# Layer 0 scores from per-head queries and keys in quarters of the array

## The edit

Queries and keys are kept apart, two heads to a tile of 128 rows: of eight tiles per half, the even ones hold queries and the odd ones keys. A score product then uses 64 rows and 64 columns of the array, and goes to one of two banks by the head's parity; two banks are claimed as a pair, and both are reported when the pair is full. The layout of the probabilities and the maxima follows. The folding of query and key weights at the start is gone (that of the stored keys stays); the loads change with it.

```diff
-                for t in range(NT):
-                    o = claim(("rough", a, t))
...
-                    for h in range(HH):
-                        if t == 0:
-                            pe.wait_ge(sem["q16_made"], up("q16_made", HH * a + h + 1))
                         for w in range(2):
-                            mm = pe.matmul(o[SEG * w:SEG * (w + 1), SEG * h:SEG * (h + 1)], q16[:, h, k:k + SEG],
-                                           hT16[:, k:k + SEG], start=False, stop=(h == HH - 1), skip_group_check=True)
-                    mm.then_inc(sem["rough_made"], 1)
+                for y in range(2):
+                    pair = [claim(("rough", a, 2 * y + r)) for r in range(2)]
...
+                    for c in range(CH):
+                        if y == 0:
+                            pe.wait_ge(sem["q16_made"], up("q16_made", HH * a + 2 * c + 2))
+                        for t in range(2):
+                            for r in range(2):
+                                rows = slice(DH0 * r, DH0 * (r + 1))
+                                for w in range(2):
+                                    k = P * (2 * y + t) + SEG * w
+                                    n = 2 * c + t
+                                    mm = pe.matmul(pair[r][SEG * w:SEG * (w + 1), SEG * n:SEG * (n + 1)], q16[rows, 2 * c, k:k + SEG],
+                                                   q16[rows, 2 * c + 1, k:k + SEG], start=False, stop=(n == HH - 1), skip_group_check=True)
+                                if n == HH - 1:
+                                    mm.then_inc(sem["rough_made"], 1)
...
-                    for t in range(NT):
-                        o = claim(("scores", a, t))
-                        for w in range(2):
-                            k = P * t + SEG * w
-                            pe.matmul(o[SEG * w:SEG * (w + 1), :].rearrange("p (h q) -> p h q", h=HH), neg[0:MROW + 2, :],
-                                      QS8[0:MROW + 2, :, k:k + SEG], start=True, stop=False, skip_group_check=True)
-                        for w in range(2):
-                            k = P * t + SEG * w
-                            mm = pe.matmul(o[SEG * w:SEG * (w + 1), :].rearrange("p (h q) -> p h q", h=HH), hT[:, k:k + SEG],
-                                           q32[:, :, k:k + SEG], start=False, stop=True, skip_group_check=True)
-                        mm.then_inc(sem["scores_made"], 1)
+                    pe.wait_ge(sem["q_copied"], up("q_copied", HH * (a + 1)))
+                    for y in range(2):
+                        pair = [claim(("scores", a, 2 * y + r)) for r in range(2)]
+                        for r, o in enumerate(pair):
+                            for w in range(2):
+                                pe.matmul(o[SEG * w:SEG * (w + 1), :].rearrange("p (c t q) -> p c t q", c=CH, t=2), neg[0:MROW + 2, :],
+                                          rows8[:, :, r, y, :, w, :], start=True, stop=False, skip_group_check=True)
+                        for c in range(CH):
+                            for t in range(2):
+                                for r in range(2):
+                                    rows = slice(DH0 * r, DH0 * (r + 1))
+                                    for w in range(2):
+                                        k = P * (2 * y + t) + SEG * w
+                                        n = 2 * c + t
+                                        mm = pe.matmul(pair[r][SEG * w:SEG * (w + 1), SEG * n:SEG * (n + 1)], q32[rows, 2 * c + 1, k:k + SEG],
+                                                       q32[rows, 2 * c, k:k + SEG], start=False, stop=True, skip_group_check=True)
+                                    if n == HH - 1:
+                                        mm.then_inc(sem["scores_made"], 1)
...
-            pe.wait_ge(s_scaled, 1)
-            fold_heads(range(HH))
...
-            fold_heads(range(HH, H))
...
-            load("wkT", place["wkT"], "keys")
-            load("gbc", place["gbc"], "keys")
             sp.dma_start(xin[:, :, :], x_d[0].rearrange("(t p) d -> p t d", p=P)).then_inc(sem["x_loaded"], 16)
+            load("small", small[:, :], "small")
+            load("wqk0", place["wqk0"], "qk_first")
             load("wqT", place["wqT"], "fold")
-            load("small", small[:, :], "small")
             load("pmkT", place["pmkT"], "fold")
+            load("wqk1", place["wqk1"], "qk_second")
```

More of the change, by code:

```diff
@@ L276, in build @@
         loads = {name: ctx.enter_context(nc.semaphore(f"loaded_{name}"))
-                 for name in ("keys", "fold", "small", "masks", "wv", "wg", "wu", "selw", "layer0", "mask1", "w1", "qk1", "layer1")}
-        s_scaled = ctx.enter_context(nc.semaphore("keys_scaled"))
+                 for name in ("qk_first", "qk_second", "fold", "small", "masks", "wv", "wg", "wu", "selw", "layer0", "mask1", "w1", "qk1", "layer1")}
         s_folded = ctx.enter_context(nc.semaphore("folded_weights_made"))
-        s_upper = ctx.enter_context(nc.semaphore("folded_weights_rounded"))
-        s_kept = ctx.enter_context(nc.semaphore("folded_weights_kept"))
+        s_upper = ctx.enter_context(nc.semaphore("query_key_weights_rounded"))
+        s_kept = ctx.enter_context(nc.semaphore("query_key_weights_kept"))
         s_const = ctx.enter_context(nc.semaphore("constants_converted"))
@@ L340, in build, with probs @@
         v = big[:, 6144:8192].rearrange("p (t n) -> p t n", t=NT)
-        PT = big[:, 8192:10240].rearrange("p (t h q) -> p t h q", t=NT, h=HH)
+        PT = big[:, 8192:10240].rearrange("p (u n q) -> p u n q", u=NT, n=HH)
+        def probs(rows, t, h):
+            return PT[rows, 2 * (t // 2) + h % 2, 2 * (h // 2) + t % 2, :]
         v1 = big[:, 6144:8192].rearrange("p (t h c) -> p t h c", t=NT, h=H)
@@ L402, in build @@
         x_d, out_d = ins["x"], out
-        staged = [("wkT", 0), ("wqT", 1024), ("gbc", 2048), ("pmkT", 2176), ("mask0", 2432), ("selpm", 2496)]
+        staged = [("mask0", 2432), ("selpm", 2496), ("wqT", 6144), ("pmkT", 7168), ("wqk0", 8192), ("wqk1", 9216)]
         place = {name: big[0:ins[name].shape[0], at:at + ins[name].shape[1]] for name, at in staged}
@@ L416, in blocks @@
             return place[name].rearrange("p (a b) -> p a b", a=n)
-        fold = [2, 6, 3, 7, 4, 5]
+        fold = [5, 6]
         assert [plan[0, job][0] for job in ["xT", "hT"] + [("q", 0, h) for h in range(HH)]] == [0, 1, 2, 3, 4, 5, 6, 0, 1, 2]
@@ L589, in rough0 @@
                 mm.then_inc(sem["rough_pm_made"], 1)
-                for t in range(NT):
-                    o = claim(("rough", a, t))
-                    for w in range(2):
-                        pe.matmul(o[SEG * w:SEG * (w + 1), :].rearrange("p (h k) -> p h k", h=HH), identb[:, SEG * w:SEG * (w + 1)],
-                                  mask0[:, :].rearrange("p (o k) -> p o k", o=1).broadcast_to([P, HH, SEG]),
-                                  start=True, stop=False, skip_group_check=True)
-                    for h in range(HH):
-                        if t == 0:
-                            pe.wait_ge(sem["q16_made"], up("q16_made", HH * a + h + 1))
-                        for w in range(2):
-                            k = P * t + SEG * w
-                            mm = pe.matmul(o[SEG * w:SEG * (w + 1), SEG * h:SEG * (h + 1)], q16[:, h, k:k + SEG],
-                                           hT16[:, k:k + SEG], start=False, stop=(h == HH - 1), skip_group_check=True)
-                    mm.then_inc(sem["rough_made"], 1)
+                for y in range(2):
+                    pair = [claim(("rough", a, 2 * y + r)) for r in range(2)]
+                    for o in pair:
+                        for w in range(2):
+                            pe.matmul(o[SEG * w:SEG * (w + 1), :].rearrange("p (h k) -> p h k", h=HH), identb[:, SEG * w:SEG * (w + 1)],
+                                      mask0[:, :].rearrange("p (o k) -> p o k", o=1).broadcast_to([P, HH, SEG]),
+                                      start=True, stop=False, skip_group_check=True)
+                    for c in range(CH):
[11 more added lines that the diff above has]
+                                    mm.then_inc(sem["rough_made"], 1)
@@ L668, in _ @@
                 rows = slice(r, r + DH0)
-                mm = pe.matmul(banks[:, fold[4 + h % 2], PM * c:PM * (c + 1)], place["wqT"][rows, P * c:P * c + P],
+                mm = pe.matmul(banks[:, fold[h % 2], PM * c:PM * (c + 1)], place["wqT"][rows, P * c:P * c + P],
                                place["pmkT"][rows, PM * h:PM * (h + 1)], start=True, stop=True)
             mm.then_inc(s_folded, 1)
-            fold_heads(range(HH, H))
             pe.wait_ge(loads["small"], 16)
@@ L676, in _ @@
             for h in range(HH):
-                pe.wait_ge(s_kept, min(max(2, h + 1), 6))
+                pe.wait_ge(s_kept, 2 if h < 3 else 4)
                 queries(first, claim_first, 0, range(h, h + 1))
@@ L744, in weighted_values0 @@
```

(56 more changed lines are left out.)

## The program it belongs to

```python
h = rmsnorm(x, gamma)
q, k, v = jnp.split(h @ w_qkv, 3, axis=-1)          # 16 heads x 64
q, k, v = (fold(q), fold(k), fold(v))               # windows of 64 tokens
k = jnp.concatenate([pmk, k], axis=3)
v = jnp.concatenate([pmv, v], axis=3)
sim = jnp.einsum('bwhid,bwhjd->bwhij', q, k) * DIM_HEAD ** (-0.5)
attn = softmax(jnp.where(mask, sim, -jnp.inf))
out = jnp.einsum('bwhij,bwhjd->bwhid', attn, v)     # then @ w_out
```

## Where the time went without the edit

| what | value |
|---|---|
| median of three runs | 1213.82 us |
| profiled execution, its own time | 1208.44 us |
| its span | 1206.4 us |
| TensorE matmul busy | 1110.3 us (92%), 12753 instructions |
| VectorE, ScalarE, GpSimd busy | 771.0, 566.8, 256.4 us |
| chain that ended last, TensorE's share | 65% |
| mean granted TensorE clock | 0.986 |

### Profiler output for the unedited kernel

The page is one execution under the profiler, slowest core; times in us unless marked ns, Lnnn a source line. Parts: engine busy times, 40 slices in busy tenths (PEclk is TensorE's granted clock), DMA queues, the critical chain, the costliest instruction groups (busy, mean ns, idle before and its releaser), DMA issues.

```text
span 1206.4 us, 30850 instructions
## 1 busy us (share of the span) xinstructions
PE 1110.3 (92%) x12753; PEld 768.3 (64%) x12848; DVE 771.0 (64%) x1821; ACT 566.8 (47%) x1033; POOL 256.4 (21%) x568
## 2 busy tenths in 40 slices
PE   6898989999899989999899998999989999899887
PEld 5477746777477764867557774577736776476653
DVE  7756775567764676646865577556766557753572
ACT  4434465253643547335454446534465353643235
POOL 1211043110421014120250203411043110412013
PEclk9899999999999999999999999999999999999898
DMA  7000300003000220003010030000310003000120
GB/s 267 20 4 2 93 26 19 3 19 77 25 20 3 69 39 12 21 2 93 17 29 3 2 93 24 21 3 3 93 25 19 4 20 75 15 20 4 61 46 11
DMA packets 34655, 42.27 MB, mean 35 GB/s; under 512 B 3562, under 2 KB 29298, under 8 KB 34482
## 3 DMA queue, kind: packets, MB, share of 16 engines
q1 hardware_dynamic: 34516, 40.30, 12.5%
HBM read 25.08 MB, written 15.20 MB: 33 GB/s over the span
## 4 chain that ended last, share of the span: by engine, by line
PE 65%; DVE 18%; DMA 6%; ACT 5%; issue 5%; POOL 1%; SPq 1%; DVEq 0%; POOLq 0%; ACTq 0%
PE banks L561 11%; PE banks L545 7%; DVE mx L1566 6%; PE banks L546 6%; PE banks L547 6%; PE banks L910 5%; PE banks L765 4%; PE banks L882 4%; PE banks L554 4%; PE banks L894 3%; DMA KS<-scratch 3%; PE banks L744 3%; ACT big L1128 2%; DMA scratch<-big 2%; PE banks L879 2%
## 5 line engine op out<-in xcount | busy, mean ns | idle before, releaser
L1566 DVE TENSOR_REDUCE mx<-banks 128x1 f32<-128x384 f32 (+3 forms) x352 | 206.0, 633 | 85.5 <-PE banks L882 84.5
L1128 ACT ACTIVATE big<-banks 128x512 f32<-128x512 f32 (+1 forms) x352 | 176.6, 560 | 111.9 <-PE banks L894 110.4
L1206 POOL TENSOR_SCALAR_AFFINE_SELECT big<-big 128x128 f32<-128x128 f32 (+2 forms) x352 | 123.5, 351 | 436.6 <-ACT big L1128 426.6
L957 ACT ACTIVATE big<-banks 128x512 f32<-128x512 f32 x192 | 114.5, 598 | 141.3 <-PE banks L547 128.1
L1187 POOL TENSOR_SCALAR_AFFINE_SELECT big<-big 64x512 f32<-64x512 f32 x128 | 83.9, 656 | 331.6 <-ACT big L1045 317.4
L882 PE MATMUL banks<-KS,QS 96*128 96x384 bf16 (+3 forms) x512 | 118.9, 301 | 13.1 <-DMA KS<-scratch 5.9
L894 PE MATMUL banks<-QS,KS 98*128 98x256 bf16 (+3 forms) x512 | 113.2, 302 | 4.1 <-DMA QS<-mrows 3.8
L910 PE MATMUL banks<-big 128*32 128x512 f32 (+3 forms) x1024 | 96.6, 455 | 10.9 <-POOL big L1206 10.9
L1030 ACT ACTIVATE act<-banks 128x512 f32<-128x512 f32 x64 | 38.4, 601 | 142.6 <-PE banks L547 142.0
L1444 DVE SCALAR_TENSOR_TENSOR glu<-act,banks 128x512 f32<-128x512 f32 x64 | 43.8, 684 | 79.2 <-ACT act L1030 77.1
L1460 DVE TENSOR_TENSOR oT<-banks,spread 128x512 f32<-128x512 f32 x64 | 42.7, 689 | 80.2 <-PE banks L561 47.2
(11 more groups left out here) (238 smaller groups left out, 2172.5 us busy)
## 6 DMA issues: line engine op xcount, KB each, us to landing
scratch<-big SPq DMA_DIRECT2D x16, 384.0 KB, 2.9
QS<-scratch SPq DMA_DIRECT2D x32, 192.0 KB, 3.9
KS<-scratch SPq DMA_DIRECT2D x32, 192.0 KB, 4.6
scratch<-big SPq DMA_DIRECT2D x16, 256.0 KB, 2.5
xin<-in_x SPq DMA_DIRECT2D x8, 256.0 KB, 2.8
x<-in_x SPq DMA_DIRECT2D x8, 256.0 KB, 3.0
scratch<-big SPq DMA_DIRECT2D x16, 128.0 KB, 2.0
out<-hn SPq DMA_DIRECT2D x8, 256.0 KB, 2.4
```

The costliest lines, as they stand in the source:

```text
L957: scalar.activation(dst, src, ACT.Copy).then_inc(sem[done], 1)
L1128: scalar.activation(ring[:, m % RING, 0:w * k], bank(b, ("scores1", m))[:, 0:w * k], ACT.Exp)\
L1206: pool.affine_select(out=block_, in_=block_, compare_op=ALU.is_ge, fill=0.0, base=0, pattern=[[0, k], [1, P]], channel_multiplier=-1).then ...
L1566: dve.reduce_max(mx1[:, 0, t, h0:h0 + k], bank(b, ("rough1", slot))[:, 0:w * k].rearrange("p (h k) -> p h k", h=k), AX)\
```

## Expected

TensorE, busy 92% of the span, was taken to set the pace. Exact scores 7 us, rough scores 2.4 and start 4, about 13 us off 1213.8, gave 1200 us, 8 in 10 between 1185 and 1210.

## On the chip

The edit saved 0.84% of the run time.

The changed kernel takes 1200.85 us (median of six runs, 1197.52 to 1204.21), the kernel before 1211.33 us (six runs, 1207.32 to 1214.14). The ratio is 0.9916, with a 95% interval of 0.9894 to 0.9938: about 10 us faster.

What follows compares the result with a forecast made beforehand.

Steps and rivals of the forecast that it cites:

- TensorE saves 1.4 us per half in the exact scores: Exact scores of each half on TensorE: 64 products of 64 by 64 take about 3.0 us, 1.4 less, 22 over 16 halves.
- the eight products for the maxima: Within the exact scores' stage on TensorE: four concurrent pairs, about 0.22 us each, counted in its about 3.0 us.
- The masks keep most of it: Ahead of the sums: GpSimd's eight masks take 6.15 us in a row, so most of the exact scores' saving is lost.
- A first half keeps 0.7 us, a second 0.2: Exact scores' gain left after mask slack of 1.02 and 0.49 us and masks beginning 0.3 later; 7 us over eight sequences.
- The rough scores give 0.15 us per half, 2.4 in all: Rough scores of each half: same count of products, a guessed gain of 0.15 us per half, 2.4 us in all.
- The start gives 4 us: First sequence's chain: both query and key weight folds (2.06 us each) and VectorE's key scaling go, about 4 us off.
- Without the masks' cap it would be nearer 1186 us: Whole kernel: if GpSimd's masks did not hold back the exact scores' gain, the time would be nearer 1186 us.

## Looking back

### Why the prediction was right in its total and its mechanism, and wrong in how the gain is made up

The kernel went from 1211.33 to 1200.85 us (ratio 0.9916, 0.9894 to 0.9938), and 1200 us was predicted. **The main cause of the gain is the exact scores in quarters of the array: with them alone put back to products over 128 rows (on operands that do not match, for the time only) the kernel took 1208.73 us, 8 us more. The main reason why the gain is not larger is GpSimd's causal masks: with each mask call cut to half its columns the changed kernel took 1192.27 us, 9 us less, while the same cut left the kernel before where it was (1210.46 against 1212.04 us).**

- *TensorE saves 1.4 us per half in the exact scores.* Nearly: 4.43 us became 3.28, so 1.15. The products cost what was read off the weighted values, which have the same form: 1.16 us for 32 of them here, 2.09 us for 64 there. The rest is mostly the eight products for the maxima, which were put at 0.9 us and take 1.1: four of them take 0.55 us ahead of the scores of each pair of banks.
- *The masks keep most of it.* Right. Eight calls take 6.14 us in a row whatever TensorE does, and begin 0.4 us later than before, since banks are handed over in pairs. TensorE now waits for them ahead of the sums in nearly every half, 12.5 us in all. The Trainium skill says, in "TensorEngine Tiling (Array Packing)", section "Performance Considerations", that tiling quickens TensorE and not the emptying of PSUM behind it. The trace agrees: one of ScalarE's exponents, which empty the banks, takes 0.60 us before and after. They are not what ends last here, though; that is the masks behind them.
- *A first half keeps 0.7 us, a second 0.2.* The first kept 0.54. The second was the step that failed: ahead of the sums it kept 0.03 us, but another 0.5 came back further on. Before, TensorE waited 0.53 us for VectorE's expert product ahead of the weighted values; now VectorE works on while TensorE waits for the masks, and that wait is gone. Two waits in a row on different engines do not add up: time spent in the first was taken off the second. With the old exact scores alone put back, the 0.53 us wait was there again.
- *The rough scores give 0.15 us per half, 2.4 in all.* The size was near, though it was called a guess: the rough scores of a second half went from 1.99 to 1.92 us, those of the next sequence from 2.04 to 1.90, together 1.7 us over eight sequences. Whether the second kind is kept is not shown, as layer 1's attention, which comes soon after, waits for a transfer (1.52 us at that place before the change). The kernel with rough and exact scores both put back took 1207.58 us, which cannot tell this share from none.
- *The start gives 4 us.* By the trace this was too much: the first product of the queries came 3.83 us earlier, but the first exact score only 1.50. The first products of the queries followed each other at 0.43 us, ten times over, where the later ones, and those before the change, follow at 0.23, which takes back 2 us. The turn from 0.43 to 0.23 us comes at 20.86 us, and the trace's first record of the granted clock, a full 1.00, begins at 20.9 us; the profile prints 1.00 for the stretch ahead of it too, but no record lies behind that. The other five traces fit: where the first record comes before the first product of the queries (18.3 us, the kernel before) no step is slow, and where it comes behind it (20.8 to 23.8 us, four runs) the steps turn within 0.2 us of it. So these products most likely ran at the lower of TensorE's two levels, because they now come before the clock has risen. The Trainium skill, in "TensorE: Matmul & The Clock Gate", Part 1, gives these levels as 1.2 and 2.4 GHz. By an estimate from its figures 512 columns take 0.43 us at the lower level and 0.21 at the upper one; the trace's steps of 0.43 and 0.23 us lie close to that. What the start saves changes from one execution to the next: the kernel before with short masks had seven slow steps as well, and the first exact score came at 39.56 and 41.59 us in the two traces with the old start and at 38.06 to 39.36 in the four with the new one. The kernel with both score products put back was still 4 us (2 to 7) faster than the kernel before, but in its trace the first exact score comes only 0.6 us earlier, and no row shows where the rest would lie. So the start's share stays open.
- *Without the masks' cap it would be nearer 1186 us.* With short masks it was 1192. The next limit comes at once: the weighted values then wait 0.69 us for ScalarE's copies of the spread reciprocals.

So the mechanism was right and the close total was in part luck. The terms erred on both sides: the second halves kept more than thought, the start less. The base was off as well: the forecast took 13.4 us off 1213.8 us, the median of three runs, where six runs gave 1211.33, and the gain measured is 10.5 us. The pieces worked out from the trace are about 8 us for the exact scores, up to 1.7 for the rough scores and 1.5 for the start, where single executions differ by more than that; the separate runs support the first within some 5 us and are too coarse for the others.

### To carry to other kernels

Before shortening a stage of TensorE, follow what its results feed: the gain ends where the next chain that TensorE cannot hasten (here eight mask calls, 6.1 us, with a slack of 0.5 to 1.0 us) becomes the last to arrive. Then look one wait further, since a wait that moves forward lets other engines catch up and can take away a later one. Shortening the engine that caps, with a kernel that leaves half its work out, on both the old and the new kernel, shows in two runs whether it is the cap and what lies behind it.

### What the runs showed of the hardware

Products of 64 by 64 in the four quarters follow each other quickly in spite of the many instructions: 64 matmul records and as many weight loads in 1.16 us, 18 ns a record, and the 128 records of the sums in 1.48 us, under 12 ns.

TensorE's clock fell for short stretches in the midst of busy work. Windows of the changed kernel (us, each engine's busy time, granted clock, DMA): one layer 1 stage with such a stretch, the next without, and the stretch.

```profile
421.30:476.70 55.40, 50.64 (x416) 28.68 (x415) 40.81 (x107) 30.26 (x59) 15.34 (x44) 0.97 0.12 23
565.90:619.50 53.60, 48.79 (x417) 28.43 (x417) 40.79 (x108) 30.16 (x59) 15.38 (x44) 1.00 0.12 24
440.50:444.50 4.00, 4.00 (x21) 1.24 (x20) 2.40 (x7) 1.31 (x3) 0.58 (x2) 0.57 0.03 6
```

TensorE is busy in all of the 4.00 us and is granted 0.57, near the lower of its two levels; the stage is 1.8 us longer. The kernel before had such stages too (55.3 us at 0.97, 53.9 at 1.00), and the mean clock of the profiled run is 0.980 after and 0.986 before. Over all its runs the changed kernel was granted slightly less: 0.980 to 0.987 in six runs (median 0.983), against 0.983 to 0.990 in 28 runs of the kernel before (median 0.986). The changed kernel with only the exact scores put back shows what that is worth: its three runs at 0.974 to 0.976 took 1219.61 to 1221.36 us, its four at 0.987 to 0.990 took 1203.96 to 1206.50, about 1.1 us for each 0.001. By that estimate the lower clock costs the changed kernel some 3 us. Whether the quarter products are what lowers it is not shown.
